# Layer-0 linear attention of a Trainium2 megakernel: keys in natural rows, queries masked by head, one context tile for four quartets

**Profile.** One profiled execution on the slowest core, in us unless ns is written; L12 is line 12 of the kernel. 1 busy time (PEld: TensorE's weight loads), 2 busy tenths in 40 slices (PEclk: granted clock), 3 DMA queues, 4 the chain that ended last, 5 costly groups with the idle time before them and its releaser, 6 DMA issues. The chain is left out here.

```text
span 6032.4 us, 97232 instructions
## 1 busy us (share of the span) xinstructions
PE 4713.6 (78%) x37160; PEld 2735.5 (45%) x37160; DVE 3697.0 (61%) x11081; ACT 1851.2 (31%) x2829; POOL 2161.3 (36%) x2704
## 2 busy tenths in 40 slices
PE   5979797979797979595877868778687786877772
PEld 3444445444444444363443544535435444354442
DVE  3646464646464646364768567686686766857765
ACT  2333343334333334242323224132331322412320
POOL 1323232323232222444525236153361443614525
PEclk9989898989898989797888888888888888888886
DMA  4000000000000000372000000000000000000000
GB/s 146 6 18 6 18 6 18 6 18 6 18 6 18 6 18 6 112 232 74 4 15 13 8 20 4 15 14 6 18 6 12 18 5 17 8 9 20 3 15 5
DMA packets 141914, 146.71 MB, mean 24 GB/s; under 512 B 31256, under 2 KB 126042, under 8 KB 141042
## 3 DMA queue, kind: packets, MB, share of 16 engines
q1 hardware_dynamic: 114274, 93.48, 5.3%
q0 software_dynamic: 18432, 37.79, 2.2%
q10 hardware_dynamic: 8736, 8.91, 0.5%
HBM read 69.64 MB, written 62.59 MB: 22 GB/s over the span
## 5 line engine op out<-in xcount | busy, mean ns | idle before, releaser
L792 DVE CUSTOM_DVE_ANT_0 twin<-twin,w_mask_row 128x512 f32<-128x512 f32 (+3 forms) x2048 | 951.0, 521 | 329.7 <-PE twin L1761 328.3
L1761 PE MATMUL twin<-arena 32*128 32x128 f32 (+3 forms) x4096 | 799.4, 517 | 39.6 <-DMA arena<-hres 16.8
L1779 PE MATMUL twin<-arena 32*128 32x128 f32 (+3 forms) x4096 | 784.2, 499 | 35.3 <-DVE arena L792 33.9
L1707 PE MATMUL twin<-w_ident_b 128*128 128x512 bf16 x1536 | 454.9, 450 | 383.7 <-DVE mv L752 157.9
L1435 ACT ACTIVATE arena<-twin 128x768 f32<-128x768 f32 (+1 forms) x544 | 479.3, 881 | 691.6 <-PE twin L1790 387.5
L1779 PEld LDWEIGHTS twin<-arena 32*128 32x128 f32 x4096 | 342.8, 195 | 471.7 <-issue 283.3
L695 POOL TENSOR_SCALAR ve<-mv 128x4 f32<-128x4 f32 x128 | 27.7, 216 | 1467.8 <-DVE mv L752 1467.2
L321 POOL DMA_INDIRECT got<-sorted_y,back x288 | 281.1, 976 | 539.6 <-ACT ring L1641 289.0
L1707 PEld LDWEIGHTS twin<-w_ident_b 128*128 128x128 bf16 x1536 | 157.7, 112 | 651.5 <-DVE mv L752 180.6
L313 POOL DMA_INDIRECT sorted_x<-got,w_mo_first_slots x288 | 282.4, 981 | 467.5 <-DVE ring L866 302.2
L1761 PEld LDWEIGHTS twin<-arena 32*128 32x128 f32 x4096 | 353.6, 204 | 196.8 <-issue 109.2
(11 more groups left out here) (440 smaller groups left out, 10008.1 us busy)
## 6 DMA issues: line engine op xcount, KB each, us to landing
sorted_y<-arena SPq DMA_DIRECT2D x96, 256.0 KB, 2.8
sorted_x<-zeros ACTq DMA_DIRECT2D x2, 4096.0 KB, 19.9
a<-sorted_x SPq DMA_DIRECT2D x64, 128.0 KB
b<-sorted_x SPq DMA_DIRECT2D x64, 128.0 KB, 2.5
hres<-sorted_x SPq DMA_DIRECT2D x64, 128.0 KB
sorted_x<-got,w_mo_first_slots POOLq DMA_INDIRECT x288
got<-sorted_y,back POOLq DMA_INDIRECT x288
x_out<-w_l_w SPq DMA_DIRECT2D x18, 256.0 KB, 2.3
```

What stands on the lines that cost most here:

```text
L792: last = dve.tensor_tensor_reduce(s[:, e, at:at + w], s[:, e, at:at + w], W["mask_row"][:, T - w:T], -1.0, 3e38, ALU.add, ALU.min, into)
L1707: pe.matmul(into, ident_b, ident_b.unsqueeze(1).broadcast_to([P, NT, P]), start=True, stop=True, skip_group_check=True)
L1761: last = pe.matmul(s[:, e, at:at + w], queries[r, P * i:P * (i + 1)], keys[r, 0:w], start=(at == 0), stop=True, skip_group_check=True)
L1779: last = pe.matmul(s[:, e, at:at + w], keys[r, P * m:P * (m + 1)], queries[r, P * m:T], start=(at == 0), stop=(tag == "l2"), skip_group_ch ...
```

**Starting point.**

| | before |
|---|---|
| median of 3 runs | 6033.78 us (5996.2 to 6043.12) |
| the profiled execution: span, by which alone its time is known | 6032.4 us |
| busy PE / DVE / ACT / POOL | 4713.6 / 3697.0 / 1851.2 / 2161.3 us |
| share of the span | 78 / 61 / 31 / 36% |
| instructions | 97232 |

**Computes.**

```python
q, k = relu(q), relu(k)                        # x @ qkv_w + qkv_b, 16 heads of D = 8
q_cos, q_sin = q * cos_w, q * sin_w            # cos_w, sin_w: cos / sin(pi/2 * position / l)
k_cos, k_sin = k * cos_w, k * sin_w
context = einsum(q_cos, cumsum(einsum(k_cos, v))) + einsum(q_sin, cumsum(einsum(k_sin, v)))
norm = sum(q_cos * cumsum(k_cos)) + sum(q_sin * cumsum(k_sin))
output = context / (norm + EPS) @ out_w + out_b
```

**Change tried.** Keys and queries are projected once per sequence in natural feature rows. The keys stay so; four masked copies of the queries, made on ScalarE by a scale and bias that are zero for other heads, pick one head out of each row group. The score products of a quartet run chunk by chunk over four row groups, into both twins, and the next quartet's wait for both masked products. The values of all four quartets of a sequence accumulate into one PSUM tile, the states into another (no adds on VectorE), and the state's share of the context is added once per sequence. The norm comes from running sums of the keys (two VectorE scans per sequence) times the queries, both products on GpSimd, and one matmul pair. One Ln, Exp and division serve a sequence, and the output projection has one step in place of four. Some buffers move into the space of `mo_wgu`, whose load moves from the start to the expert stage. Cut to its core (bodies that are only removed are left out):

```diff
-        loaded_first = [name for name in dram if name not in EXPERTS_ONLY]
+        loaded_first = [name for name in dram if name not in EXPERTS_ONLY + LOADED_WITH_EXPERTS]
...
+        l0_vz = [before(of_seq * q, of_seq).rearrange("p (t r) -> p t r", t=NT) for q in PAIR]
+        l0_vn = [before(of_seq * q, of_seq).rearrange("p (t j r) -> p t j r", t=NT, j=HG)[:, :, :, 0:P].rearrange(
+            "p t j (g c) -> p t g j c", c=LAT)[:, :, :, :, 0:DH] for q in PAIR]
+        l0_k = [before(2 * of_seq + T * q, T) for q in PAIR]
+        l0_cum = [before(2 * of_seq + 2 * T + 2 * T * q, 2 * T).rearrange("p (s t) -> p s t", s=2) for q in PAIR]
...
+                            sp.dma_start(W["mo_wgu"][:, NE1 * P * g:NE1 * P * (g + 1)],
+                                         dram["mo_wgu"][:, NE1 * P * g:NE1 * P * (g + 1)]).then_inc(sg["e_wgu"], 16)
...
                                 if (layer, of_layer) == (0, 1):
+                                    for q in PAIR:
+                                        pool.wait_ge(sg["l0_k"], q + 1)
+                                        pool.tensor_tensor(l0_cum[q], l0_k[q].unsqueeze(1).broadcast_to([P, 2, T]),
+                                                           W["l0_cs_feat"], ALU.mult).then_inc(sg["l0_kc"], 1)
+                                        pool.wait_ge(sg["l0_q"], q + 1)
+                                        pool.tensor_tensor(l0_qcs[q], l0_q[q].unsqueeze(1).broadcast_to([P, 2, T]),
+                                                           W["l0_cs_feat"], ALU.mult).then_inc(sg["l0_qcs"], 1)
                                     for m in range(2 * QUARTETS):
+                                        if m in (4, 8):
+                                            q = m // 4 - 1
+                                            pool.wait_ge(sg["l0_summed"], 2 * (q + 1))
+                                            pool.wait_ge(sg["l0_qcs"], q + 1)
+                                            pool.tensor_tensor(l0_cum[q], l0_cum[q], l0_qcs[q],
+                                                               ALU.mult).then_inc(sg["l0_weights"], 1)
                                         pool.wait_ge(sg["l0_probt"], m + 1)
                                         send_rows(pool, sg, (m,))
...
+                            def take_state(q, c):
+                                dve.wait_ge(sg[f"l0_state_mm{q}"], c + 1)
+                                dve.tensor_tensor(l0_st[q][:, c], bank[6 + q][:, 0:2 * P].rearrange("p (s c) -> p s c", s=2),
+                                                  W["l0_diag"].unsqueeze(1).broadcast_to([P, 2, P]),
+                                                  ALU.mult).then_inc(sg[f"l0_state_taken{q}"], 1)
+                            def sum_keys(q):
+                                dve.wait_ge(sg["l0_kc"], q + 1)
+                                for s in range(2):
+                                    dve.tensor_tensor_scan(l0_cum[q][:, s], l0_cum[q][:, s], W["l0_none"], 0.0, ALU.add,
+                                                           ALU.add).then_inc(sg["l0_summed"], 1)
+                            def divide(q):
+                                dve.wait_ge(sg["l0_inverse"], q + 1)
+                                dve.wait_ge(sg["l0_av"], HG * (q + 1))
+                                dve.tensor_tensor(l0_y[q], bank[OUT_BANK[q]], l0_inv[q], ALU.mult).then_inc(sg["l0_ctx"], 1)
+                            for q in PAIR:
+                                take_keys_values(q)
+                            for c in range(QUARTETS):
+                                weigh_lags(2 * c)
+                                weigh_lags(2 * c + 1)
+                                if c in SUM_AT:
+                                    sum_keys(SUM_AT.index(c))
+                                if c in STATE_AT:
+                                    take_state(*STATE_AT[c])
+                                if c == HG + 1:
+                                    divide(0)
+                            for q in PAIR:
+                                i = dve.tensor_tensor(HR[q][:], A[q][:], W["l0_bo"].unsqueeze(1).broadcast_to([P, NT, D]),
+                                                      ALU.add)
+                            done(i)
+                            divide(1)
+                            for q in PAIR:
...
+                            def take_key_rows(q):
+                                act.wait_ge(sg["l0_k_mm"], q + 1)
+                                act.activation(l0_k[q], bank[5], ACT.Relu, bias=W["l0_rows"][:, 0:1]).then_inc(sg["l0_k"], 1)
+                            def take_query_rows(q):
                                 act.wait_ge(sg["l0_q_mm"], q + 1)
+                                for j in range(HG):
+                                    act.activation(l0_q4[q][:, j], bank[4], ACT.Relu, bias=W["l0_rows"][:, 2 + j:3 + j],
+                                                   scale=W["l0_rows"][:, 2 + HG + j:3 + HG + j]).then_inc(sg["l0_q4"], 1)
+                                act.activation(l0_q[q], bank[4], ACT.Relu, bias=W["l0_rows"][:, 1:2]).then_inc(sg["l0_q"], 1)
+                            def weigh_keys(q):
+                                act.wait_ge(sg["l0_kv"], 2 * (q + 1))
+                                for t in range(NT):
+                                    for s in range(2):
+                                        i = act.activation(l0_kcs[q][:, t, s], B[q][:, t], ACT.Relu,
+                                                           scale=W["l0_cs_tok"][:, s, t:t + 1])
+                                i.then_inc(sg["l0_kcs"], 1)
+                            def invert(q):
+                                act.wait_ge(sg["l0_norm_mm"], q + 1)
+                                act.activation(l0_inv[q], bank[6 + q], ACT.Ln, bias=W["l0_eps"][:, 0:1]
                                                ).then_inc(sg["l0_log"], 1)
+                                act.wait_ge(sg["l0_log"], q + 1)
+                                act.activation(l0_inv[q], l0_inv[q], ACT.Exp, scale=-1.0).then_inc(sg["l0_inverse"], 1)
+                            take_key_rows(0)
+                            take_query_rows(0)
+                            take_key_rows(1)
+                            weigh_keys(0)
+                            take_query_rows(1)
+                            weigh_keys(1)
+                            for q in PAIR:
+                                invert(q)
...
+                            def scores(c4):
                                 q, j = divmod(c4, HG)
+                                pe.wait_ge(sg["l0_k"], q + 1)
+                                pe.wait_ge(sg["l0_q4"], c4 + 1)
+                                if c4 == 0:
+                                    pe.wait_ge(sg["l0_kv"], 2)
+                                else:
+                                    pe.wait_ge(sg["l0_probt"], 2 * c4)
                                 for c in range(NT):
                                     tok = slice(P * c, P * (c + 1))
+                                    for half in range(2):
+                                        for e in range(2):
+                                            r = rows_of(2 * half + e)
+                                            i = pe.matmul(twin[half][:, e, tok], l0_k[q][r, tok], l0_q4[q][r, j, tok],
+                                                          start=(c == 0), stop=True, skip_group_check=True)
+                                        if c == NT - 1:
+                                            i.then_inc(sg["l0_scores"], 1)
+                            def state(q, c):
+                                if c == 0:
+                                    pe.wait_ge(sg["l0_kcs"], q + 1)
+                                    pe.wait_ge(sg["l0_kv"], 4)
+                                else:
+                                    pe.wait_ge(sg[f"l0_state_taken{q}"], c)
+                                for s in range(2):
+                                    i = pe.matmul(bank[6 + q][:, s * P:(s + 1) * P], l0_kcs[q][:, c, s], l0_vn[q][:, c],
+                                                  start=(c == 0 and s == 0), stop=True, skip_group_check=True)
+                                i.then_inc(sg[f"l0_state_mm{q}"], 1)
 
                             def values(c4):
 
                                 q, j = divmod(c4, HG)
                                 pe.wait_ge(sg["l0_probt"], 2 * c4 + 2)
+                                if j == 0:
+                                    pe.wait_ge(sg["l0_k"], 2)
+                                    pe.wait_ge(sg["l0_q"], q + 1)
+                                into = bank[OUT_BANK[q]]
                                 for c in range(NT):
                                     tok = slice(P * c, P * (c + 1))
                                     for g in range(HG):
+                                        at = P * j + LAT * g
```

(144 more changed lines are left out.)

96 lines of the change are left out of this document (18 added, 78 removed).

**After the run.** The edit saved 3.8% of the run time.

| | before | after |
|---|---|---|
| median | 6022.84 us (5996.2 to 6043.12, 4 runs) | 5794.01 us (5781.85 to 5815.43, 4 runs) |
| ratio | | 0.9618 (95% interval 0.9584 to 0.9652) |
| profiled execution, own time | not listed | 5805.42 us |
| profiled execution, span | 6032.4 us | 5803.9 us |
| busy PE / DVE / ACT / POOL | 4713.6 / 3697.0 / 1851.2 / 2161.3 us | 4464.3 / 3667.6 / 1753.7 / 2281.7 us |

A forecast was written before the change was run, and what follows sets the result against it. TensorE was taken to set the pace of layer-0 attention, run eight times on the path. Gains of 18, 2 and 6 us make 26 per iteration, 208 in all: 6034 - 208 - 12 + 4 = 5818; predicted 5815 us, range 5730 to 5895.

The forecast's parts named there:

- TensorE sets the pace of the stage in the kernel before: Layer-0 attention: TensorE hardly rests from 394.93 to 440.59 us; VectorE has only two masked products of 1.218 us per quartet.
- The opening: Layer-0 attention up to the third quartet's scores: four projections replace sixteen, no state adds; scores from 414.01 to near 396, 18 us.
- the first scores were to come 10 us earlier: Inside the opening: the first score products can start about 10 us earlier.
- the second quartet's were to follow 6 us behind: Inside the opening: the second quartet follows the first scores some 6 us behind.
- Five quartets in the middle: After the third quartet's scores: scores and masked products alternate at 4.5 us per quartet; 24.5 against 26.6 us, gain 2 us.
- The end: End of layer-0 attention: one division and a quarter of the output products replace two quartets' copy, spread, Ln, Exp chain: 6 us.
- The start, up to the first turned input: Kernel start: loads 4.6 MB less at 363 GB/s, a gain of 12 us.
- The expert stage: Expert stage: has to load 4.2 MB more, mostly behind GpSimd's sends; 4 us taken back.
- The clock: Layer-0 attention: thinner matmul stream lowers TensorE's clock, 30 us longer per iteration, about 6060 us; slower by over 1%: 0.03.

**Why the prediction was near, and where its steps missed.**

**The main cause.** The kernel went from 6022.84 to 5794.01 us because layer-0 attention (the stage, from ScalarE's copy of the first turned, that is transposed, input to that of the second norm), run eight times, went from 82.5 to 51.8 us in the mean. Most of that is TensorE work, and waits inside it, taken off the path: in the kernel before, twelve of sixteen key and query projections left out took 12.4 us off the stage, the state's products left out 12.1, both 20.7; with the states' own products, masks and adds left out as well, the stage came to 54.5 us and the kernel to 5815.27. That is 28.0 of the 30.7 us. The last 2.7 are what lies between that kernel and the changed one, which makes the states and the norms in its own way; its parts were not tried singly. The end of the stage is at least 4.3 us shorter than in any kernel with eight inversions and four output steps (12.6 against 16.9), while its opening and middle are 1.7 us longer together than in the kernel without states.

Below, the stage of the second iteration is cut at the scores of the third and of the eighth quartet into opening, middle and end, and a forecast is the gain that was put on each.

**TensorE sets the pace of the stage in the kernel before: held.** It was busy in 78.7 of 82.3 us. Without the state's products it is still busy in all 19.93 us of the middle. VectorE, said to have only the masked products there, also has the divisions, but is busy in just 13.28 of 26.58 us.

**The opening, forecast 18 us: 17.0** (33.72 to 16.73 us). The forecast named projections, states' adds and waits together. Twelve projections left out of the kernel before took 9.5 us off its opening, and the states, left out on top of the other cuts, 7.0, or 5.9 where the granted clock was 1.00 throughout. Inside, two misses cancel: the first scores were to come 10 us earlier and came 7.6 (14.64 to 7.03 us after the turned input), and the second quartet's were to follow 6 us behind and followed 3.8.

**Five quartets in the middle, forecast 2 us: 5.8.** This is the step that failed. It priced a quartet at 1.8 for the scores, 2.4 for two masked products and 0.3 for handing over, 4.5 us in all. That the two take turns is right, but the trace has 3.70 us, with scores, masked product and wait as in these lines of the changed kernel's timeline:

```profile
355.39 1.17 PE L1954 MATMUL twin<-arena,w_mo_wgu 32*128 32x128 f32 x32 [0.87 <-DVE ring L882]
...
356.59 2.36 DVE L882 TENSOR_TENSOR ring<-twin,w_l_mask 128x1024 f32<-128x1024 f32 x2 [1.01 <-PE twin L1954]
...
359.09 1.17 PE L1954 MATMUL twin<-arena,w_mo_wgu 32*128 32x128 f32 x32 [1.52 <-DVE ring L882]
...
365.10 1.17 PE L1954 MATMUL twin<-arena,w_mo_wgu 32*128 32x128 f32 x32
...
366.31 2.35 DVE L882 TENSOR_TENSOR ring<-twin,w_l_mask 128x1024 f32<-128x1024 f32 x2 [2.54 <-PE twin L1954]
```

The term that was mis-sized is the scores step: 1.8 us is what it took before (1.82 us for the third quartet), two heads side by side; with four it is 1.17. The Trainium skill's page "TensorE: Matmul & The Clock Gate", section "Why this matters for your kernels", says that products with a short contraction run concurrently when each has a row group of its own, 3.07 times as fast with four of them at 512 columns. Here 32 records of 128 columns took 1.17 us with four heads side by side and 1.72 with two, a ratio of 1.47; the trace agrees in direction, and no run here has one head alone. One quartet of the five takes 6.01 us, where the first sequence's state products (1.60 us) and norms (1.88 us) stand ahead of the scores; four at 3.70 and this one are the 20.8 us of the middle, against 24.5 forecast. Half by half, in the old order of the scores, a quartet took 3.30 us with scores of 1.72, and the kernel 5797.14 us, so the shorter step is not what made the kernel faster; it is what the forecast's turn-taking quartet lacked.

**The end, forecast 6 us: 8.3** (22.03 to 13.75). The state's products of the last quartet were not counted there; when the state's products alone were left out of the kernel before, its end got 3.0 us shorter.

**The start, up to the first turned input, forecast 12 us: 7.7.** It was priced at the 363 GB/s moved from 20 to 40 us before. The first products wait for the last of the weights in both kernels, and that came 8.4 us sooner. Before and after, with the issue of that load:

```profile
43.37 0.43 SPq L138 DMA_DIRECT2D w_l3f_we<-l3f_we  x1
...
46.77 3.63 PE L157 MATMUL twin<-arena 64*128 64x32 f32 x32 [46.77 <-DMA w_l3f_we<-l3f_we]
```

```profile
34.72 0.44 SPq L138 DMA_DIRECT2D w_l3f_we<-l3f_we  x1
...
38.39 3.63 PE L159 MATMUL twin<-arena 64*128 64x32 f32 x32 [38.39 <-DMA w_l3f_we<-l3f_we]
```

It stands behind a row of loads issued one after another some 0.48 us apart, and while the last of them were issued the rate was far below 363 GB/s in both kernels (115 from 40 to 45 us before, 131 from 30 to 35 after). So there the issues rather than that rate seem to set the pace; how much of the 8.4 us is issues and how much transfer no run separates.

**The expert stage, forecast 4 us lost: nothing lost.** From the last router product to the second loop's first eviction it is 350.9 us after, 355.8 before, and 350.7 to 351.9 in four edited versions of the kernel before, which load nothing more there. So the 4.9 us by which it is shorter than before are not shown to be the change's.

**The clock.** The strongest way to a slower kernel, about 6060 us, was said to be a fall of TensorE's clock in this stage. It fell, but little: the granted clock was 1.00 in all three windows of the second iteration; in four of the eight iterations it was 0.50 for some 3 to 7 us late in the opening or across its end, where the stage takes 52.0 to 52.7 us in place of 51.3. What the forecast lacked is the clock elsewhere: the stage gave 245.6 us, the start 7.7 and the expert stage 4.9, yet the span only 228.5. The rest of the first loop took 11.6 us more and the second loop 18.1.

Between two stages the first loop runs the same instructions in every kernel here, and such a stretch takes 217 to 219 us at a granted clock of 0.91 or 222 to 224 at 0.88 or 0.89. Before had three of seven long ones, after four, and the kernel before without the state's products seven of seven; the rest of the 11.6 us is the last stretch, 189.3 us at 0.94 against 183.2 at 0.98. A short and a long stretch before, then after (length, then busy PE, PEld, DVE, ACT, POOL, granted clock, DMA share, GB/s):

```profile
462.62:679.82 217.20, 177.35 (x1518) 90.64 (x1518) 121.71 (x487) 77.36 (x107) 61.70 (x126) 0.91 0.04 11
156.83:380.29 223.46, 182.56 (x1518) 93.78 (x1518) 121.81 (x487) 77.36 (x107) 61.72 (x126) 0.89 0.04 11
```

```profile
117.23:334.96 217.73, 177.02 (x1518) 90.43 (x1518) 121.82 (x488) 77.28 (x107) 61.69 (x126) 0.91 0.04 11
386.26:609.27 223.01, 182.62 (x1518) 93.14 (x1518) 122.18 (x489) 77.29 (x107) 61.69 (x126) 0.89 0.04 11
```

The second loop's windows, before, after, and with fewer projections and no state's products in the kernel before, whose second loop is unchanged:

```profile
2814.20:6032.40 3218.20, 2414.36 (x14380) 1415.04 (x14380) 2200.38 (x6172) 889.33 (x1414) 1347.21 (x1068) 0.84 0.05 11
```

```profile
2567.50:5803.90 3236.40, 2436.66 (x14380) 1428.98 (x14380) 2227.45 (x6173) 889.00 (x1414) 1346.13 (x1068) 0.83 0.05 11
```

```profile
2637.60:5873.00 3235.40, 2441.19 (x14380) 1427.40 (x14377) 2210.34 (x6170) 889.60 (x1413) 1344.43 (x1068) 0.83 0.05 11
```

The same code takes 3218 or 3236 us, with the mean granted clock at 0.84 or 0.83. That the change lengthened the second loop is therefore not shown; what decides where the clock falls there stays open.

The total came within 21 us of the forecast of 5815 us because the gains in the middle and the end, under-estimated by some 6 us per iteration, 48 in all, and the expert stage, 9 better than forecast, largely cancel with these losses of 30 us, the start's 4 and the opening's 8. So the direction and the path were foreseen, and part of the nearness of the number is luck.

**What to carry to other kernels.**

Where one engine is busy in nearly every microsecond of a stage, count its work and take out what repeats: here key and query projections per quartet and state products per head, which two projections and one set of products per sequence replace. Cuts need not add up: two that bring 12.4 and 12.1 us alone brought 20.7 together. Where the new order makes two engines take turns, as scores and masked products do at 3.70 us per quartet, neither engine's busy time tells the pace any more (TensorE 16.68 and VectorE 15.84 of 20.82 us), and the turn has to be priced with each step's new length. Price a stage's gain by the stage's own length in the trace, and expect the whole kernel to differ from it: leaving out the state's products took 97 us off the eight stages, but 58.6 us off the kernel's time.

**What the hardware showed that was not expected.**

A VectorE scan of 512 elements (both inputs in SBUF) took 1.19 to 1.22 us in 24 of 32 cases, but 1.92 to 2.38 us in the eight in which it began while GpSimd was in an elementwise product. The extra time of a scan is close to the overlap in all eight (1180 ns for 1290 ns, 727 for 837). Beside GpSimd's indirect DMA issues, which overlap most of the other scans, it stayed at 1.20 to 1.22 us. The masked product, one of whose inputs is in PSUM, took 1.22 us beside the same GpSimd product. The changed kernel's scans by line (minimum, median, maximum ns), and then the first two of the second iteration beside that product:

```profile
L896 DVE TENSOR_TENSOR_SCAN w_mo_wgu<-w_mo_wgu,w_l_none x32: 1191/1208/2376, 76.9 to 2001.0; 128x512 f32<-128x512 f32 x32
```

```profile
344.34 1.22 DVE L882 TENSOR_TENSOR ring<-twin,w_l_mask 128x1024 f32<-128x1024 f32 x1
345.47 3.49 DVE L896 TENSOR_TENSOR_SCAN w_mo_wgu<-w_mo_wgu,w_l_none 128x512 f32<-128x512 f32 x2
```

```profile
344.40 2.37 POOL L717 TENSOR_TENSOR w_mo_wgu<-w_mo_wgu,w_l_cs_feat 128x1024 f32<-128x1024 f32 x1
348.44 2.70 POOL L720 TENSOR_TENSOR arena<-got,w_l_cs_feat 128x1024 f32<-128x1024 f32 x1 [1.67 <-ACT got L1514]
```

The second GpSimd product, which started 0.53 us before a scan ended, took 2.70 us in place of 2.36. The slow scan stands before VectorE's mask of the state, for which TensorE waits in the opening; how much of the wait it makes was not tried:

```profile
349.33 0.71 PE L1967 MATMUL twin<-w_mo_wgu,arena 128*128 128x128 f32 x4 [2.35 <-DVE arena L889]
```

The Trainium skill's page "GPSIMD Engine Reference", section "1. Specifications", says that GpSimd shares its SBUF interfaces with VectorE and contends with VectorE instructions that have two SBUF inputs; the trace agrees, with 1.19 us against up to 2.38.
